# Routing stage of an attention and expert kernel: VectorE's order over the four quarters of the tokens

## Chip, cores and metric

The kernel runs on one core of a Trainium2 chip. The metric is the device time of one execution in microseconds (us), taken as the median of several runs. The engines of the core are called here TensorE (PE), VectorE (DVE), ScalarE (ACT), GpSimd (POOL) and SyncE (SP); each works through an instruction queue of its own, in order, and they meet through semaphores.

## What is computed

The input is `x`, 4096 tokens of 256 channels in float32, and a sparse adjacency matrix. The reference, cut to what matters:

```python
# x: (4096, 256), adj: (4096, 4096) bool, about 2 in 4096 set
x = x + gnn(layernorm(x), adj, Wq, Wk, Wv)      # masked attention over the neighbours
xn = layernorm(x)
probs = softmax(xn @ W_router)                   # 8 experts
topk_p, topk_i = top_k(probs, 2)                 # the best two of each token
combine = one_hot(topk_i) * topk_p / topk_p.sum()
for e in range(8):                               # W1[e]: 256 x 1024, W2[e]: 1024 x 256
    out += combine[:, e] * (relu(xn @ W1[e] + b1[e]) @ W2[e] + b2[e])
x = x + out
```

The part of concern here is the one between attention and experts: adding the attention result to `x`, the second layernorm, the router's logits, the choice of two experts for each token, and the sorting of the normalized token rows into one region of a DRAM buffer for each expert.

## The kernel before

The kernel has three stages. Attention goes over 32 tiles of 128 tokens and ends at about 420 us of the trace. Routing goes over the same 32 tiles in four quarters of 8 tiles (`QT = 8`), from about 422 to 542 us. The expert stage then reads sorted rows in tiles of 256 (`T`), runs both matrices of one expert after the other on TensorE, and adds each result to the output; it lasts to the end of the span.

In routing each quarter passes these steps. The order of the work on an engine is the order in which its instructions are written; between engines only the semaphores named here set it.

- VectorE, `measure(q, b)` (line 821): for each of 8 tiles it adds the attention result to `x_all` (line 826), takes statistics (lines 830, 833), then adds epsilon for the whole quarter (line 843, gives `var_ready`), waits for ScalarE's square root (`std_ready`), takes the reciprocal (line 845), refines it and ends with line 852 (gives `norm_ready`).
- ScalarE, `route(q, b)` (line 1389): the square root (line 1391), then, when `norm_ready` and `xg_free` allow, 8 activations that write the normalized rows to `xg` (line 1396), with 8 copies of transposed tiles between them (line 1402), and the copy of the quarter's logits (line 1404, gives `lg_ready`). The square root of the next quarter stands behind that copy in ScalarE's queue. An activation table load stands ahead of the root in the first of the two quarters of the loop body.
- TensorE, `route(q, b)` (line 1187): transposes of `xg` (line 1193), the router's matmuls (line 1202), and, when VectorE has given `oh_ready`, two matmuls that rank the tokens within their expert (lines 1209 and 1210, give `rank_ps`). The ranks stand ahead of the next quarter's transposes.
- VectorE, `route(q, b)` (line 861): starts with line 871 after `lg_ready`; takes both maxima and their experts, waits for `rank_ps`, and computes the row of each token in its expert's region (line 897, gives `placed`). It keeps the running end of each expert's rows in `row_end`, so the routes run in the order of the quarters.
- GpSimd, `scatter(q, b)` (line 498): waits for `placed`, `xg_ready` and `extras_ready` and issues 16 indirect DMAs (line 504), one for each of 8 tiles and both experts, from `xg` to the buffer `expert_in`. 64 in all. Before the first of them it splits the first expert's weights (`split_first`, line 487).
- SyncE: stores `x_all` of each quarter after its measure (`store_x2`, line 372), loads the second expert's weights between the stores of quarters 1 and 2 (`load_weights`, line 375), and gives `xg_free` when the scatters of the quarter two before have landed. `xg`, `mv2` and `rs2` have two buffers, `b` = quarter modulo 2. After all 64 scatters it loads the first expert tile (`load_tile`, line 402).

VectorE writes out its order by hand. Before, quarter 0 is measured first, and then each route stands behind the measure of the next quarter, the middle part as a `Fori` loop that runs once. Inside the loop a wait on a register's value is followed by an instruction that advances a counter (`wait_alone`, line 320).

Of the kernel before, what the change touches and what calls it, by code (L numbers as in the profile page):

```python
# [44 lines left out]
NT = N // P  # L45
CC = C // P
HC = H // P
QT = 8
# [21 lines left out]
def attention_and_experts(nc, x, adj, Wq, Wk, Wv, Wr, W1, b1, W2, b2, out):  # L70
# [11 lines left out]
    with ctx:  # L82
# [237 lines left out]
        def wait_alone(eng, what, value):  # L320

            eng.wait_ge(what, value)
            if not isinstance(value, int):
                eng.sem_inc(passed[eng.engine], 1)
# [229 lines left out]
        def _(dve):  # L554
# [251 lines left out]
            def row(a, t):  # L806
                return a[:, bass.ds(t, 1), :].rearrange("p a c -> p (a c)")
# [13 lines left out]
            def measure(q, b):  # L821

                for u in range(QT + 2):
                    if u < QT:
                        t = q * QT + u
                        dve.scalar_tensor_tensor(row(x_all, t), row(z_all, t), rl[:, 0, bass.ds(t, 1)], row(x_all, t),
                                                 ALU.mult, ALU.add).then_inc(x2_ready, 1)
                    if 1 <= u <= QT:
                        wait_alone(dve, x2_ready, q * QT + u)
                        dve.bn_stats(st2[:, u - 1, :], row(x_all, q * QT + (u - 1))).then_inc(ln2_step, 1)  # L830
                    if u >= 2:
                        wait_alone(dve, ln2_step, q * (QT + MEASURE) + u - 1)
                        dve.bn_aggr(mv2[:, b, u - 2, :], st2[:, u - 2, :]).then_inc(mv_ready, 1)
                k = [QT]

                def step(ins):
                    k[0] += 1
                    ins.then_inc(ln2_step, 1)
                    wait_alone(dve, ln2_step, q * (QT + MEASURE) + k[0])
                wait_alone(dve, mv_ready, q * QT + QT)  # L840
                mean, var = mv2[:, b, :, 0], mv2[:, b, :, 1]
                r, r_r, v = rs2[:, b, 0], rs2[:, b, 1], rs2[:, b, 2]
                dve.tensor_scalar(v, var, EPS, None, ALU.add).then_inc(var_ready, 1)
                dve.wait_ge(std_ready, q + 1)
                step(dve.reciprocal(r, r))

                step(dve.tensor_tensor(r_r, r, r, ALU.mult))
                step(dve.tensor_tensor(r_r, r_r, v, ALU.mult))
                step(dve.tensor_scalar(r_r, r_r, -0.5, 1.5, ALU.mult, ALU.add))
                step(dve.tensor_tensor(r, r, r_r, ALU.mult))  # L850
                step(dve.tensor_tensor(rs2[:, b, 3], mean, r, ALU.mult))
                dve.tensor_scalar(rs2[:, b, 4], rs2[:, b, 3], -1.0, None, ALU.mult).then_inc(norm_ready, 1)
                assert k[0] == QT + MEASURE

            def by_expert(a):
                return a.unsqueeze(1).to_broadcast([P, QT, E])

            def by_token(a):
                return a.unsqueeze(2).to_broadcast([P, QT, E])

            def route(q, b):

                k = [0]

                def step(ins):
                    k[0] += 1
                    ins.then_inc(route_step, 1)
                    wait_alone(dve, route_step, q * ROUTE + k[0])
                wait_alone(dve, lg_ready, q + 1 + 1)
                wait_alone(dve, xg_free, q + 1)  # L870
                dve.tensor_copy(xg[:, b, :, TOK].bitcast(I32), tok_i[:, bass.ds(q * QT, QT)])
                for c in range(2):
                    step(dve.tensor_reduce(m12[:, c], lg[:, c], AX.X, ALU.max))
                    step(dve.tensor_tensor(cand[:], lg[:, c], by_token(m12[:, c]), ALU.is_equal))
                    step(dve.scalar_tensor_tensor(cand[:], cand[:], -float(E), by_expert(iota_f[:, 0]), ALU.mult, ALU.add))
                    step(dve.tensor_reduce(e12[:], cand[:], AX.X, ALU.min))
                    step(dve.tensor_tensor(oh[:, c], cand[:], by_token(e12[:]), ALU.is_equal))
                    if c == 0:
                        dve.tensor_scalar(xg[:, b, :, FIRST], e12[:], float(E), None, ALU.add)
                        step(dve.scalar_tensor_tensor(lg[:, 1], oh[:, 0], NEG, lg[:, 0], ALU.mult, ALU.add))  # L880
                dve.tensor_tensor(oh[:, 2], oh[:, 0], oh[:, 1], ALU.add).then_inc(oh_ready, 1)
                step(dve.tensor_copy(row_end[:, 0], row_end[:, 1]))
                dve.tensor_tensor(xg[:, b, :, LESS:CX], m12[:, 1].unsqueeze(2).to_broadcast([P, QT, CX - LESS]),
                                  m12[:, 0].unsqueeze(2).to_broadcast([P, QT, CX - LESS]), ALU.subtract).then_inc(extras_ready, 1)

                wait_alone(dve, rank_ps, q + 1)
                step(dve.tensor_copy(cnt[:, 0], psR[:, 1].rearrange("p (t e) -> p e t", e=E)))
                step(dve.tensor_tensor_scan(cnt[:, 1].rearrange("p e t -> p (e t)"), same_e[:].rearrange("p e t -> p (e t)"),
                                            cnt[:, 0].rearrange("p e t -> p (e t)"), 0.0, ALU.mult, ALU.add))
                step(dve.tensor_tensor(row_end[:, 1], cnt[:, 1, :, QT - 1], row_end[:, 0], ALU.add))  # L890
                step(dve.tensor_tensor(cnt[:, 2], cnt[:, 1], cnt[:, 0], ALU.subtract))
                step(dve.tensor_tensor(cand[:], cnt[:, 2].rearrange("p e t -> p t e"), psR[:, 0].rearrange("p (t e) -> p t e", e=E), ALU.add))
                step(dve.tensor_tensor(cand[:], cand[:], by_expert(row_end[:, 0]), ALU.add))
                for c in range(2):
                    step(dve.tensor_tensor(z[:, c], oh[:, c], cand[:], ALU.mult))
                step(dve.tensor_reduce(posq[:], z[:], AX.X, ALU.add))
                dve.tensor_copy(pos[:, b], posq[:]).then_inc(placed, 1)
                assert k[0] == ROUTE, k[0]


            measure(0, 0)
            with dve.Fori(0, NT // QT // 2 - 1) as i:
                measure(i * 2 + 1, 1)
                route(i * 2, 0)
                measure(i * 2 + 2, 0)
                route(i * 2 + 1, 1)
            measure(NT // QT - 1, 1)
            route(NT // QT - 2, 0)
            route(NT // QT - 1, 1)

            dve.tensor_copy(plan[:, 2], row_end[0:1, 1]).then_inc(ends_known, 1)

# [548 lines left out]
```

## Time and profile before

| | |
|---|---|
| median of three runs | 1002.48 us (999.99, 1002.48, 1002.50) |
| the profiled execution | 1002.19 us |
| its span, first to last instruction | 1000.5 us |
| mean granted TensorE clock | 0.864 of full speed |
| busy over the span: PE, DVE, ACT, POOL | 739.6, 601.1, 455.7, 443.0 us |
| routing, first to last `x_all` sum on VectorE | 421.8 to 476.3 us |
| scatters of line 504 | 64, the first at 454.6, the last at 537.8 us |

The profile is of one execution. Each row of its views has a start or a busy time in microseconds; a single instruction's mean in the group view is in nanoseconds. What stands in square brackets behind an instruction is the idle time of its engine just before it and the engine and line that ended it; that releaser is inferred from semaphore events, so where the named engine had long been done it was another. The chain of waits is followed back from the last instruction of the stretch.

### The profile page before, as it was taken

The page shows a single profiled execution, that of the slowest core. Times are in us where ns is not written, and L with a number is a line of the kernel's source. Part 1 is how long each engine was busy: PE and PEld are TensorE (multiplying, and loading weights), DVE is VectorE, ACT ScalarE, POOL GpSimd, SP SyncE. Part 2 cuts the span into 40 slices and gives each one's busy share as a digit, 9 for nine tenths or more (in the row PEclk, how much of TensorE's full clock was granted, in tenths as well). Part 3 has the DMA queues.
Part 4 walks back from the last instruction along what each step waited for, and adds up shares of the span by engine and source line. Part 5 has one row for each costly group of instructions (what it writes and reads, how often), then busy time and mean ns, then how long its engine had stood idle before and what let it go on. Part 6 is the DMA issues. An engine that isn't in the chain of part 4 may idle for free.

```text
span 1000.5 us, 23493 instructions
## 1 busy us (share of the span) xinstructions
PE 739.6 (74%) x6471; PEld 664.8 (66%) x6473; DVE 601.1 (60%) x2055; ACT 455.7 (46%) x1281; POOL 443.0 (44%) x498
## 2 busy tenths in 40 slices
PE   1478888888864022644531999999999999999994
PEld 1367777777752022534431998989988988899894
DVE  8545555555544643887330857667676766685654
ACT  3445555555540011032311566565555555566653
POOL 2266666666630431066774233343434333434343
PEclk8569999999997566855555999999999999999997
DMA  9844424441100000153463232314242424212121
GB/s 295 263 121 119 114 54 106 119 116 30 37 18 6 20 0 0 59 167 107 157 224 105 90 119 89 105 54 137 68 139 67 146 66 143 76 51 69 45 69 39
DMA packets 88555, 95.37 MB, mean 95 GB/s; under 512 B 10522, under 2 KB 77602, under 8 KB 88380
## 3 DMA queue, kind: packets, MB, share of 16 engines
q1 hardware_dynamic: 69836, 60.40, 20.5%
q0 software_dynamic: 18672, 34.44, 10.9%
q8 instruction: 18, 0.29, 0.1%
q14 instruction: 29, 0.24, 0.1%
HBM read 82.64 MB, written 28.87 MB: 111 GB/s over the span
## 4 chain that ended last, share of the span: by engine, by line
PE 35%; DVE 21%; issue 17%; POOL 10%; DMA 8%; ACT 8%; DVEq 1%; POOLq 1%; ACTq 0%; SPq 0%
PE psE L1250 9%; POOL expert_in L504 6%; DMA acc<-out,tok_next 4%; DVE prod L644 4%; PE psH L1239 4%; PE psH L1241 4%; PE psH L1240 4%; PE psE L1252 4%; ACT diag L1319 3%; DVE vals L622 2%; POOL out L529 2%; PE psY L1088 2%; PE psX L1226 1%; ACT masks L1326 1%; POOL nbr L469 1%
## 5 line engine op out<-in xcount | busy, mean ns | idle before, releaser
L1428 ACT ACTIVATE z_all<-psH,b1T 128x256 f32<-128x256 f32 x296 | 142.3, 481 | 162.2 <-PE psH L1241 162.2
L459 POOL DMA_INDIRECT nbr<-xn_rows,idx x160 | 160.6, 1004 | 119.1 <-DVE idx L634 75.6
L1250 PE MATMUL psE<-w_parts,h_hi 128*128 128x512 f32 x552 | 209.9, 406 | 3.8 <-DVE h_lo L991 3.2
L1239 PE MATMUL psH<-x_hi,w_hi 128*128 128x256 f32 (+1 forms) x592 | 166.4, 281 | 11.3 <-issue 7.8
L991 DVE TENSOR_TENSOR h_lo<-z_all,h_hi 128x256 fp32r<-128x256 f32 x296 | 122.8, 425 | 82.9 <-ACT h_hi L1429 82.9
L1241 PE MATMUL psH<-x_hi,w_lo 128*128 128x256 f32 (+1 forms) x592 | 166.3, 281 | 0.0
L1240 PE MATMUL psH<-x_lo,w_hi 128*128 128x256 f32 (+1 forms) x592 | 166.1, 281 | 0.0
L1252 PE MATMUL psE<-w_parts,h_lo 128*128 128x256 f32 x552 | 155.1, 281 | 0.0
L1429 ACT ACTIVATE h_hi<-psH,b1T 128x256 fp32r<-128x256 f32 x296 | 141.8, 479 | 0.0
L529 POOL DMA_INDIRECT out<-y_out,tok_now x74 | 78.9, 1067 | 114.0 <-DVE y_out L967 102.6
L1239 PEld LDWEIGHTS psH<-x_hi,w_hi 128*128 128x128 f32 x592 | 112.7, 190 | 22.2 <-issue 14.3
L1250 PEld LDWEIGHTS psE<-w_parts,h_hi 128*128 128x128 f32 x552 | 104.0, 188 | 21.4 <-issue 6.1
L1241 PEld LDWEIGHTS psH<-x_hi,w_lo 128*128 128x128 f32 x592 | 112.9, 191 | 0.0
L1240 PEld LDWEIGHTS psH<-x_lo,w_hi 128*128 128x128 f32 x592 | 112.8, 191 | 0.0
L1088 PEld LDWEIGHTS psY<-diag,nbr 128*128 128x128 f32 x640 | 84.7, 197 | 32.1 <-ACT diag L1319 29.4
L1088 PE MATMUL psY<-diag,nbr 128*128 128x128 f32 x640 | 90.0, 298 | 21.1 <-ACT diag L1319 21.1
L1252 PEld LDWEIGHTS psE<-w_parts,h_lo 128*128 128x128 f32 x552 | 104.5, 189 | 0.0
L520 POOL DMA_INDIRECT acc<-out,tok_next x74 | 76.8, 1038 | 48.4 <-POOL tok_next L515 33.7
L504 POOL DMA_INDIRECT expert_in<-xg,pos x64 | 62.9, 983 | 34.3 <-issue 18.9
L622 DVE MAX8 vals<-masks 128x8 f32<-128x512 bf16 x32 | 22.2, 695 | 82.3 <-ACT masks L1326 82.3
L644 DVE CUSTOM_DVE_ANT_0 prod<-q_sb,nbr 128x256 f32<-128x256 f32 x160 | 57.7, 420 | 16.8 <-DMA nbr<-xn_rows,idx 16.8
L525 POOL COPY tok_now<-tok_next 128x2 uint32<-128x2 uint32 x37 | 8.3, 225 | 101.4 <-DMA acc<-out,tok_next 101.4
(290 smaller groups left out, 1281.0 us busy)
## 6 DMA issues: line engine op xcount, KB each, us to landing
adj_in<-in_adj SPq DMA_DIRECT2D x8, 2048.0 KB
w_raw<-in_L_ffn_W SPq DMA_DIRECT2D x16, 1024.0 KB, 5.7
x_in<-expert_in SPq DMA_DIRECT2D x38, 260.0 KB
x_all<-in_x SPq DMA_DIRECT2D x4, 1024.0 KB, 9.0
xn_rows<-z_all SPq DMA_DIRECT2D x4, 1024.0 KB
out<-x_all SPq DMA_DIRECT2D x4, 1024.0 KB, 4.9
nbr<-xn_rows,idx POOLq DMA_INDIRECT x176, 2.4
expert_in<-pad_row SPq DMA_DIRECT2D x8, 260.0 KB, 3.2
```

Source lines behind the costliest of these rows:

```text
L459: pool.indirect_dma_start(nbr[:, u * K + k, :], None, xn_rows, bass.IndirectOffsetOnAxis(ap=idx[:, u, k:k + 1], axis=0), bounds_check=ROW0 ...
L504: pool.indirect_dma_start(expert_in, bass.IndirectOffsetOnAxis(ap=pos[:, b, c, u:u + 1], axis=0), xg[:, b, u, :], None).then_inc(scattered ...
L529: pool.indirect_dma_start(out, bass.IndirectOffsetOnAxis(ap=tok_now[:, q:q + 1], axis=0), y_out[:, q, :], None, bounds_check=N - 1, oob_is ...
L991: dve.tensor_tensor(h_lo[:, hc, :], h_f[:, hc, :], h_hi[:, hc, :].bitcast(F32), ALU.subtract).then_inc(hl_ready, 1)
L1088: last = pe.matmul(psY[:, c * P:(c + 1) * P], nbr[:, u * K + k, c * P:(c + 1) * P], diag[:, u % 2 * K + k, :], start=(k == 0), stop=(k == ...
L1239: pe.matmul(psH[:, hc % 4, cols], w1_hi[:, b, k, m], x_hi[:, k, cols], start=(k == 0), stop=False)
L1240: pe.matmul(psH[:, hc % 4, cols], w1_hi[:, b, k, m], x_lo[:, k, cols], start=False, stop=False)
L1241: last = pe.matmul(psH[:, hc % 4, cols], w1_lo[:, b, k, m], x_hi[:, k, cols], start=False, stop=(k == CC - 1))
L1250: pe.matmul(psE[:, q, :], h_hi[:, hc, m], w2_parts[:, b, hc].rearrange("p s c -> p (s c)"), start=(hc == 0), stop=False)
L1252: last = pe.matmul(psE[:, q, 0:C], h_lo[:, hc, m], w2_parts[:, b, hc, 0, :], start=False, stop=(hc == HC - 1))
L1428: act.activation(h_f[:, hc, :], psH[:, hc % 4, 0:T], ACT.Relu, bias=b1T[:, e * HC + hc:e * HC + hc + 1])
L1429: act.activation(h_hi[:, hc, :], psH[:, hc % 4, 0:T], ACT.Relu, bias=b1T[:, e * HC + hc:e * HC + hc + 1]).then_inc(hf_ready, 1)
```

## The change

Only VectorE's program changes. The functions `measure` and `route` stay as they are; the sequence of their calls is written out without a loop, and its order is another.

```diff
             measure(0, 0)
-            with dve.Fori(0, NT // QT // 2 - 1) as i:
-                measure(i * 2 + 1, 1)
-                route(i * 2, 0)
-                measure(i * 2 + 2, 0)
-                route(i * 2 + 1, 1)
-            measure(NT // QT - 1, 1)
-            route(NT // QT - 2, 0)
-            route(NT // QT - 1, 1)
+            route(0, 0)
+            measure(1, 1)
+            measure(2, 0)
+            route(1, 1)
+            measure(3, 1)
+            route(2, 0)
+            route(3, 1)
```

With `NT // QT // 2 - 1` = 1 the order was: measure 0, measure 1, route 0, measure 2, route 1, measure 3, route 2, route 3. It becomes: measure 0, route 0, measure 1, measure 2, route 1, measure 3, route 2, route 3. Two calls change places: route 0 and measure 1. In the unrolled form the quarter numbers are constants, so the waits are on constants and the counter instructions behind them fall away.

## Rows read from the trace of the kernel before

**Rows 1.** The chain of waits, 405 to 560 us: shares by line.

```profile
by line: POOL expert_in L504 37.9%; issue 16.1%; PE psL L1202 4.4%; PE codes L1165 4.0%; PE psXT L1193 3.7%; DMA expert_in<-xg,pos 3.2%; PE psT L1165 2.5%; DVE x_all L826 2.4%; PE psK L1165 2.2%; PE psH L1239 1.9%; DMA x_in<-expert_in 1.8%;
```

**Rows 2.** Groups by line, 421 to 538 us: xcount | busy us, mean ns | idle before, releasers.

```profile
L504 POOL DMA_INDIRECT expert_in<-xg,pos x64 | 62.9, 983 | 34.3 <-issue 18.9 <-ACT xg L1396 15.4
```

**Rows 3.** GpSimd in order of time, 330 to 560 us: start, duration, instruction [idle before].

```profile
454.61 1.23 POOL L504 DMA_INDIRECT expert_in<-xg,pos  x1 [13.12 <-ACT xg L1396]
...
474.69 0.97 POOL L504 DMA_INDIRECT expert_in<-xg,pos  x1 [0.30 <-issue]
...
495.05 0.97 POOL L504 DMA_INDIRECT expert_in<-xg,pos  x1 [0.30 <-issue]
498.33 0.96 POOL L504 DMA_INDIRECT expert_in<-xg,pos  x1 [2.31 <-ACT xg L1396]
...
537.79 0.97 POOL L504 DMA_INDIRECT expert_in<-xg,pos  x1 [0.30 <-issue]
```

**Rows 4.** The chain of waits piece by piece, 535 to 549 us: start, duration.

```profile
537.79 2.45 DMA expert_in<-xg,pos
...
542.22 2.78 DMA x_in<-expert_in
```

**Rows 5.** VectorE in order of time, 415 to 560 us.

```profile
429.34 0.20 DVE L845 RECIPROCAL rs<-rs 128x8 f32<-128x8 f32 x1 [0.28 <-ACT rs L1391]
...
445.01 0.20 DVE L845 RECIPROCAL rs<-rs 128x8 f32<-128x8 f32 x1 [2.09 <-ACT rs L1391]
...
446.34 0.17 DVE L871 COPY xg<-tok_i 128x8 int32<-128x8 int32 x1
...
453.24 0.18 DVE L897 CAST pos<-posq 128x16 uint32<-128x16 f32 x1
453.33 0.87 DVE L826 SCALAR_TENSOR_TENSOR x_all<-z_all,rl,x_all 128x256 f32<-128x256 f32 x2
...
459.84 0.33 DVE L843 TENSOR_SCALAR rs<-mv 128x8 f32<-128x8 f32 x1
462.73 0.20 DVE L845 RECIPROCAL rs<-rs 128x8 f32<-128x8 f32 x1 [2.57 <-ACT rs L1391]
...
490.16 0.17 DVE L871 COPY xg<-tok_i 128x8 int32<-128x8 int32 x1
...
497.07 0.17 DVE L897 CAST pos<-posq 128x16 uint32<-128x16 f32 x1
508.96 0.17 DVE L871 COPY xg<-tok_i 128x8 int32<-128x8 int32 x1 [11.72 <-ACT lg L1404]
```

**Rows 6.** ScalarE in order of time, 418 to 560 us.

```profile
444.66 0.21 ACT L1404 COPY lg<-psL 128x64 f32<-128x64 f32 x1 [1.13 <-PE psL L1202]
...
446.66 1.58 ACT L1396 ACTIVATE xg<-x_all,rs 128x256 f32 x3 [1.68 <-DVE rs L852]
...
460.76 0.21 ACT L1404 COPY lg<-psL 128x64 f32<-128x64 f32 x1 [1.14 <-PE psL L1202]
461.20 1.28 ACT L1391 ACT_TABLE_LOAD   x1 [0.22 <-issue]
...
477.48 1.58 ACT L1396 ACTIVATE xg<-x_all,rs 128x256 f32 x3 [14.78 <-SPq L389]
...
488.48 0.21 ACT L1404 COPY lg<-psL 128x64 f32<-128x64 f32 x1 [1.14 <-PE psL L1202]
...
497.72 1.58 ACT L1396 ACTIVATE xg<-x_all,rs 128x256 f32 x3 [8.91 <-SPq L389]
```

**Rows 7.** TensorE in order of time, 418 to 560 us.

```profile
449.68 0.66 PE L1209 MATMUL psR<-oh,tri 128*128 128x64 f32 x2 [5.06 <-DVE oh L881]
```

**Rows 8.** SyncE's queue in order of time, 400 to 560 us.

```profile
442.22 1.85 SPq L378 DMA_DIRECT2D w_raw<-in_L_ffn_W  x2
```

**Rows 9.** One line, the scatters of line 504: time from issue to landing.

```profile
DMA to landing us min/median/max: 2.4/2.6/8.0
```

**Rows 10.** Busy time by stretch: us, engines busy (x), PEclk, DMA share, GB/s.

```profile
446.00:472.00 26.00, 11.91 (x56) 11.31 (x56) 19.72 (x90) 8.65 (x19) 13.43 (x14) 0.50 0.42 147
```

## Prediction

> **What bounds the kernel now.** I went from the whole to the stretch that the diff touches. The chain of waits from 405 to 560 us gives 37.9% of that stretch to the scatters of line 504 and the next entry only 4.4% [rows 1]. The groups of instructions from 421 to 538 us say why: 64 scatters, 983 ns each, 62 of them preceded by nothing but about 0.3 us of "issue", two by a real wait [rows 2]. From the 33rd (498.33) to the 64th (537.79) they come every 39.46 / 31 = 1.273 us [rows 3], so once the first quarter is routed GpSimd's queue sets the pace, and the stage ends with the landing of the 64th: 2.45 us to land, then SyncE, then the first expert tile's load at 542.22 [rows 4].
>
> The reader should see two things in the two real waits. First, the view names ACT xg as the releaser, but all activations of quarter 0 were long done at 454.61. What came just before is VectorE's last instruction of route (line 897): it starts at 453.24, the first scatter at 454.61, 1.37 us later; for quarter 2 it is 497.07 and 498.33, 1.26 us [rows 3, 5]. So GpSimd waits for **placed**, which VectorE gives. Second, three quarters never starve it, since their `placed` is there before the preceding 16 scatters end. What the change is worth is therefore read from one question for each quarter: is `placed` there when GpSimd has finished the quarter before?
>
> **The change part by part.** Nothing is added or removed. The loop had one trip, so the same four measures and four routes run; only route(0) and measure(1) change places, and so measure(1) and measure(2) now stand in a row, with no route between them. The instructions that advance a counter behind waits on register values go away in the unrolled part; route(2), which was outside the loop, takes 6.91 us to line 897 (490.16 to 497.07) and route(0), which was inside, 6.90 (446.34 to 453.24) [rows 5], so I cost them at zero, with 0.3 us either way.
>
> *Route(0) earlier.* Before, VectorE is held at line 845 of measure(1) until ScalarE has copied quarter 0's logits (444.66) and taken the square root behind it; it starts route(0) at 446.34 [rows 5, 6]. Now it waits for the logits alone. Their copy starts 11.00 us after the quarter's first activation (477.48 to 488.48), and for quarter 3 that makes 497.72 + 11.00 = 508.72, with route starting at 508.96 [rows 5, 6], so route follows the copy's start by 0.24 us. Route(0) starts at 444.90, 1.44 us earlier, takes the same 6.90 us to line 897 (446.34 to 453.24) and gets there at 451.80. The first scatter moves from 454.61 to 453.17.
>
> *Measure(1) later.* It starts 0.09 us after line 897 starts (453.24, 453.33), so at 451.89. Its cost is that of measure(2) of before, 453.33 to 459.84 = 6.51 us to line 843 [rows 5] and which ran beside scatters as measure(1) now does. Line 843 at 458.40; the root is idle work for ScalarE now, so line 845 follows as in quarter 0, after 0.17 us of its own and 0.28 of idle time: 458.85. The first activation of xg comes 1.65 us after line 845 (445.01 to 446.66): 460.50. The logits' copy 11.00 later: 471.50. Queued behind this on ScalarE is the root of quarter 2.
>
> *Measure(2), ahead of route(1) as before, but now starting when quarter 1 has only just been measured.* Measure(2) reaches its line 843 by 460.18 + 6.51 = 466.7 and stands at line 845 for ScalarE, which is in quarter 1 until 471.50, then reloads its table and takes the root. Before, line 845 of that quarter came 1.97 us after the logits' copy (460.76 to 462.73): now 473.47. Behind that waiting instruction stands route(1), and behind route(1)'s `placed` the scatters 17 to 32. Route(1) starts 1.33 us after line 845 (445.01 to 446.34) at 474.80, line 897 at 481.70, the 17th scatter 1.26 us later at **483.0**. It was at 474.69 + 1.27 = 475.96.
>
> Scatters 1 to 16, shifted as they are, use 21.35 us (454.61 to 475.96), so GpSimd would be ready for the 17th at 474.5. It stands idle for 8.5 us: the only place where the change costs.
>
> ScalarE's table reload is one place where the skill is weighed. The row shows the load at 461.20 lasting 1.28 us, and line 845 starting at 462.73 [rows 5, 6], so nothing but the load and the root lies between. The Trainium skill, page "ScalarE: Activation LUTs", section "What ACT_TABLE_LOAD costs", gives some 1.28 us for the load plus about 1.38 us of drain. By the row the sum stays at +5.5; with the page's drain beside it, it would be +6.9.
>
> *The later quarters.* Quarter 2's activations need the 16th scatter landed (xg_free) and TensorE's ranks of quarter 1 out of its queue. The ranks start 3.34 us after route begins (446.34 to 449.68) [rows 5, 7], so at 478.14, and the logits' copy 11.08 after them (449.68 to 460.76): 489.2. Quarter 2's line 897 is at about 489.2 + 0.36 + 1.33 + 6.90 = 497.8 while scatters 17 to 32 occupy GpSimd until 483.0 + 16 x 1.273 = 503.4: the moved ranks cost nothing, covered by 5.6 us less 1.3 of latency. The wait of 2.0 us that stood before the 33rd scatter (495.05 + 1.27 to 498.33) disappears: **-2.0**.
>
> Quarter 3 is the tight one. Its activations follow the 32nd scatter's start by 2.67 us (495.05 to 497.72). The 32nd is now at 483.0 + 19.1 = 502.1; activation 504.8, logits 515.8, route 516.0, line 897 at 522.9, the 49th scatter at 524.2, while the queue would have been free at 502.1 + 17 x 1.273 = 523.7. So **+0.5** here; 0 if the 1.26 us of latency is hidden under running scatters, +0.8 if it is 1.37 and route takes 0.2 more. The 64th is at 524.2 + 19.1 = 543.3 against 537.79.
>
> Sum: -1.4 (earlier start) + 8.5 (hole before the 17th) - 2.0 (wait before the 33rd) + 0.5 = **+5.5 us**, bounds +5.0 and +5.8. The plan of the tiles and the eight pad writes hang on route(3), 7 us later than before, but 16 scatters and their landing still follow it. Everything after 542 us is the same program shifted. The profiled execution took 1002.19 us with a span of 1000.5; it stands 0.3 under the median of 1002.48, so no correction: 1002.19 + 5.5 = **1007.7**.
>
> **The rivals.**
> *Covered (1002.2 to 1005).* The stage's end hangs on something else, or the expert stage gives the shift back. For it: one of three runs of the kernel before is 2.5 us under the other two, for no reason the profile shows. Against: in the chain nothing but 1.98 us of SyncE's own instructions lies between the 64th landing (537.79 + 2.45) and the tile's load (542.22) [rows 4].
>
> *Slower still, by the scatters themselves (about 1008.8).* The 2 MB of expert 1's weights leave SyncE after store_x2(1), at 442.22 before [rows 8] and at about 458 now, in the midst of scatters 1 to 16, and both measures run beside them too. The first scatter of before took 1.23 instead of 0.97 us [rows 3], and one landing took 8.0 us [rows 9]. If all 16 cost 1.53 apart and the last landed after 8.0: 453.2 + 15 x 1.53 + 8.0 = 484.1, logits 495.1, line 897 503.7, the 33rd scatter at 505.0 against 503.4, which leaves +1.1 at the end over my sum, since the 0.5 before the 49th is then covered. Smaller disturbances fall into the hole.
> The Trainium skill ("SBUF — State Buffer", section "A bandwidth-pool intuition that's wrong (but worth ruling out)") makes such a stall a lock by VectorE on the descriptor writer, of 620 ns turning into some 3100. The mean of 983 ns over 64 scatters, many beside VectorE, doesn't show that here [rows 2].
>
> *Table reload with a drain (1009.1).* The reload of quarter 2 stands on the path now, with 1.4 us more than its old neighbours show. That is the rule of "ScalarE: Activation LUTs" cited above.
>
> *Faster: the quarters shrink (996.2).* TensorE was granted 0.50, its 1.2 GHz level, between 446 and 472 us [rows 10]. If in the new order it stood at 2.4 GHz, at most half of the 11.0 us from activation to logits could go, 5.5 for each quarter (an upper bound: it takes all 11.0 for TensorE's). Twice that before the 17th scatter puts it at 472.0, and the 64th starts 47 x 1.273 = 59.8 later at 531.8: -6.0. It decides from the point where the 17th comes before 478.0 (478.0 + 59.8 = 537.8), 5.0 us earlier than I have it, so 2.5 us out of each quarter's 11. Against: TensorE has longer pauses now than before, and was at the lower level in the shorter ones.
>
> That the order is not what the diff says can be excluded: it is a written sequence on one in-order queue.
>
> **How the numbers follow.** Forecast 0.81, covered 0.10, scatters 0.04, drain 0.02, faster 0.03. A measurement of this kernel can tell about 0.3%, 3 us, from no change. Slower by more: forecast, scatters, drain and a small part of covered, 0.88; within 0.3%: 0.09; faster 0.03. The range takes the bounds +5.0 and +5.8, below them the 2.5 us by which one run of three stood apart and a little of the covered case, above them the scatters and the drain: 1004.5 to 1010.0.
>
> **What would show it.** In the changed kernel's trace: first scatter at 453.2; 17th at 483.0 after an idle time of 8.5; no wait before the 33rd; 0.5 before the 49th; 64th at 543.3; line 845 of quarter 2 idle for 6 to 7 us; expert tile load at 547.7. The prediction is wrong if route(1) starts much before 474, or if the load starts 5 us later and the end doesn't.

## The result and the profile after

The changed kernel takes 1009.38 us (median of 3, 1008.12 to 1009.40) against 1002.48 before; the ratio is 1.0073, 95% interval 1.0047 to 1.0099. Its profiled execution took 1009.40 with a span of 1007.7, against 1002.19 and 1000.5: 7.2 us more. Measured a second time beside other runs (e6 below) the ratio is 1.0063 (1.0046 to 1.0080). The forecast was 1007.7 us, between 1004.5 and 1010.0, slower. Two executions far outside their kernels' others, one of e7 (1189.33 us) and one of e10 (1883.78 us), are left out of the ratios.

GpSimd in order of time in the changed kernel, the rows that answer to [rows 3]: the 1st, 16th, 17th, 32nd, 33rd, 48th, 49th and 64th scatter.

```profile
454.26 1.23 POOL L504 DMA_INDIRECT expert_in<-xg,pos  x1 [12.73 <-issue]
...
474.65 0.97 POOL L504 DMA_INDIRECT expert_in<-xg,pos  x1 [0.30 <-issue]
484.40 1.26 POOL L504 DMA_INDIRECT expert_in<-xg,pos  x1 [8.77 <-ACT xg L1395]
...
503.94 0.96 POOL L504 DMA_INDIRECT expert_in<-xg,pos  x1 [0.30 <-issue]
505.20 0.97 POOL L504 DMA_INDIRECT expert_in<-xg,pos  x1 [0.30 <-issue]
...
524.29 0.98 POOL L504 DMA_INDIRECT expert_in<-xg,pos  x1 [0.30 <-issue]
526.04 0.97 POOL L504 DMA_INDIRECT expert_in<-xg,pos  x1 [0.77 <-issue]
...
545.15 0.96 POOL L504 DMA_INDIRECT expert_in<-xg,pos  x1 [0.30 <-issue]
```

The 17th scatter comes after 8.77 us of idle time: that is where the change costs. The wait before the 33rd, 2.31 us in [rows 3], is down to the 0.30 that stands between any two scatters. Before the 49th there are 0.77. Again the view names an activation of ScalarE as the releaser of the 17th, and again what came just before it is VectorE's line 897:

VectorE in order of time in the changed kernel, answering to [rows 5]: start, duration, instruction, idle time before it.

```profile
429.98 0.17 DVE L843 TENSOR_SCALAR rs<-mv 128x8 f32<-128x8 f32 x1
...
445.99 0.17 DVE L871 COPY xg<-tok_i 128x8 int32<-128x8 int32 x1 [11.48 <-ACT lg L1403]
...
452.90 0.17 DVE L897 CAST pos<-posq 128x16 uint32<-128x16 f32 x1
...
459.50 0.33 DVE L843 TENSOR_SCALAR rs<-mv 128x8 f32<-128x8 f32 x1
460.10 0.20 DVE L845 RECIPROCAL rs<-rs 128x8 f32<-128x8 f32 x1 [0.28 <-ACT rs L1390]
...
474.90 0.20 DVE L845 RECIPROCAL rs<-rs 128x8 f32<-128x8 f32 x1 [6.61 <-ACT rs L1390]
...
476.23 0.17 DVE L871 COPY xg<-tok_i 128x8 int32<-128x8 int32 x1
...
483.14 0.17 DVE L897 CAST pos<-posq 128x16 uint32<-128x16 f32 x1
...
524.79 0.17 DVE L897 CAST pos<-posq 128x16 uint32<-128x16 f32 x1
```

ScalarE in the changed kernel, answering to [rows 6]. The diff takes one line out, so the program's later lines are counted one lower: 1395 is line 1396 of before, 1403 is 1404, 1390 is 1391.

```profile
434.74 1.59 ACT L1395 ACTIVATE xg<-x_all,rs 128x256 f32 x3 [4.34 <-DVE rs L852]
...
461.93 1.58 ACT L1395 ACTIVATE xg<-x_all,rs 128x256 f32 x3 [1.86 <-DVE rs L852]
...
472.93 0.21 ACT L1403 COPY lg<-psL 128x64 f32<-128x64 f32 x1 [1.13 <-PE psL L1201]
473.37 1.28 ACT L1390 ACT_TABLE_LOAD   x1 [0.22 <-issue]
...
506.59 1.58 ACT L1395 ACTIVATE xg<-x_all,rs 128x256 f32 x3 [15.61 <-SPq L389]
...
517.59 0.21 ACT L1403 COPY lg<-psL 128x64 f32<-128x64 f32 x1 [1.14 <-PE psL L1201]
```

Read the three together. Route(0) starts 0.25 us after the copy of its logits (445.74 to 445.99), no longer behind a root. Measure(1) ends late, so quarter 1's first activation is at 461.93 where it was at 446.66. Its logits are copied at 472.93. VectorE has been standing at line 845 of measure(2) for 6.61 us (474.90) and has to wait for the table load at 473.37 as well. Only then does it start route(1), at 476.23, and line 897 comes at 483.14, 7.2 us after GpSimd could have issued the next scatter (475.92).

The chain of waits, piece by piece, at the end of the stage, answering to [rows 4]:

```profile
545.15 2.45 DMA expert_in<-xg,pos
...
549.58 2.61 DMA x_in<-expert_in
```

From the 64th scatter to the load of the first expert tile are 4.43 us, as before (537.79 to 542.22). What the stage loses, the end loses.

One execution reached routing later than the other: line 843 of quarter 0 is at 428.90 before (0.45 ahead of the first row of [rows 5]) and at 429.98 after. I therefore count scatters from that line. The 64th comes 537.79 - 428.90 = 108.89 us after it before, and 545.15 - 429.98 = 115.17 after: **+6.28 us**. The ratio of the second measurement gives the same (0.0063 x 1002.2 = 6.3), that of the first 7.3; both intervals hold 6.28. The line stands ahead of everything that the change moves, and other runs below that measure quarter 0 and route it next reach it at 427.36 (e2), 427.90 (e12) and 429.41 (e5), so the lateness isn't counted as the change's.

### The profile page after: what moved, and what is told of

Its sections match the earlier page's. It is cut to its first block, busy times and chain, and to the rows that moved or that the text cites. A ratio compares the mean times of both kernels' runs of the same rounds, so it can differ in the third digit from the quotient of the medians.

```text
span 1007.7 us, 23490 instructions
## 1 busy us (share of the span) xinstructions
PE 740.2 (73%) x6471; PEld 664.5 (66%) x6473; DVE 598.8 (59%) x2055; ACT 455.9 (45%) x1281; POOL 441.4 (44%) x498
## 4 chain that ended last, share of the span: by engine, by line
PE 36%; DVE 22%; issue 16%; POOL 8%; ACT 8%; DMA 7%; DVEq 1%; POOLq 1%; ACTq 0%; SPq 0%
PE psE L1249 9%; PE psH L1238 5%; DVE prod L644 5%; PE psH L1240 4%; PE psH L1239 4%; POOL expert_in L504 4%; DMA acc<-out,tok_next 4%; PE psE L1251 4%; ACT diag L1318 3%; DVE vals L622 2%; POOL out L529 2%; ACT masks L1325 1%; PE psX L1225 1%; POOL nbr L469 1%; PE psY L1136 1%
```

## The experiments

The table gives for every run its ratio to the kernel before on the same chip with its interval, and three things read from its trace: idle time before the 17th and the 33rd scatter, and the 64th scatter counted from line 843 of quarter 0.

| run | ratio (95%) | idle before 17th, 33rd | 64th from line 843 |
|---|---|---|---|
| before | 1 | 0.30, 2.31 | 108.89 |
| changed | 1.0073 (1.0047 to 1.0099) | 8.77, 0.30 | 115.17 |
| changed again (e6) | 1.0063 (1.0046 to 1.0080) | 8.78, 0.30 | 115.21 |
| order of before, no loop (e1) | 0.9997 (0.9988 to 1.0007) | 0.30, 2.33 | 108.82 |
| end of measure(2) behind route(1) (e2) | 1.0041 (1.0028 to 1.0055) | 5.67, 1.06 | 112.42 |
| ScalarE's loop written out (e3) | 1.0044 (1.0029 to 1.0059) | 7.06, 0.30 | 115.43 |
| the same, early load, 4 more bytes (e7) | 1.0016 (1.0006 to 1.0026) | 7.05, 0.30 | 112.97 |
| the same, early load (e10) | 1.0048 (1.0032 to 1.0064) | 7.04, 0.30 | 112.95 |
| alternating order (e5) | 1.0105 (1.0082 to 1.0128) | 6.21, 7.39 | 119.55 |
| every measure cut in two (e4) | 0.9975 (0.9963 to 0.9986) | 0.30, 1.28 | 106.86 |
| the same, three buffers, 4 more bytes (e8) | 0.9911 (0.9895 to 0.9928) | 0.30, 0.30 | 103.91 |
| the same, three buffers (e11) | 0.9946 (0.9930 to 0.9961) | 0.30, 0.30 | 104.19 |
| before, 4 more bytes (e9) | 0.9978 (0.9968 to 0.9988) | 0.30, 1.81 | 109.18 |
| changed, sums with one input (e12) | one execution, 1004.99 us | 8.37, 0.30 | 113.59 |

The theory is that of the prediction: the stage is 64 scatters at GpSimd's pace, plus the times at which it is starved, and the new order starves it because measure(1) comes late and because route(1) stands behind the root of quarter 2.

**The order of before without the loop (e1).**

```diff
             measure(0, 0)
-            with dve.Fori(0, NT // QT // 2 - 1) as i:
-                measure(i * 2 + 1, 1)
-                route(i * 2, 0)
-                measure(i * 2 + 2, 0)
-                route(i * 2 + 1, 1)
-            measure(NT // QT - 1, 1)
...
+            measure(1, 1)
+            route(0, 0)
+            measure(2, 0)
+            route(1, 1)
+            measure(3, 1)
...
```

> The order of before, written out without the loop. Theory (the order costs, the loop doesn't): the time of before within 1 us, 17th scatter following the 16th without a wait, about 21.4 us after the first; a wait of about 2 us before the 33rd. Rival (part of the 7 us, and the 1.0 us by which the changed kernel was late before routing began, comes from the loop being gone): 1 us or more slower than before, with the sums of line 826 starting about 1 us later than at 421.8.

Measured: 0.9997, and the trace's waits are those of before to 0.02 us. So the loop and its counter instructions cost nothing that shows (the interval leaves 1.2 us at most), and the change's 6 us are the order's. The rival falls.

**The changed kernel again (e6)**, unchanged, beside the runs it had to be compared with.

> The changed kernel itself, on the chip of the next three, so that they can be compared with it as well. Theory (the hole before the 17th scatter and 0.5 us before the 49th are all of it): idle time of 8.8 before the 17th, 0.8 before the 49th, 64th scatter 6.3 us later than in the kernel before when both are counted from line 843 of quarter 0; time about 6 us over before. Rival (the 1.0 us by which it came late to routing belongs to the change): again 1 us late at the first sum of line 826, against about 421.8, and 7 us over before.

Measured: 1.0063, idle time before the 17th 8.78 (8.77 the first time), 64th at +6.32. The execution with a profile again came late to routing (line 843 at 430.00), but the ratio is what the stage alone gives, and e2, e5 and e12, which route quarter 0 early too, reach the line sooner. So I count the lateness as an execution's own; why both profiles of this kernel show it stays open.

**Is it the root wait? (e2)** Measure is cut in two, `measure` up to line 843 and `finish` from the wait for `std_ready` on; only measure(2) uses the cut.

```diff
             measure(2, 0)
             route(1, 1)
+            finish(2, 0)
             measure(3, 1)
```

> The changed kernel with measure(2) cut in two: everything up to line 843 stays ahead of route(1), the part from line 845 on goes behind it. Theory (route(1) stood behind the wait for quarter 2's root): route(1) starts 0.24 us after the copy of quarter 1's logits starts, instead of 3.30; the hole before the 17th scatter shrinks by 3.1 from 8.8 to about 5.7 us; the 64th scatter 3.0 us earlier than in the changed kernel, the time about 3 us under it and still 3 to 4 above before. Rival 1 (the hole is all the late measure(1)): no change of the hole. Rival 2 (the root wait explains all of it): the hole is gone, time that of before or less.

VectorE in this run, where line 874 is the first of route, 848 the reciprocal behind the root wait and 900 the line that gives `placed`; below it GpSimd.

```profile
470.55 0.17 DVE L874 COPY xg<-tok_i 128x8 int32<-128x8 int32 x1 [4.88 <-ACT lg L1410]
...
477.46 0.17 DVE L900 CAST pos<-posq 128x16 uint32<-128x16 f32 x1
477.54 0.19 DVE L848 RECIPROCAL rs<-rs 128x8 f32<-128x8 f32 x1
```

```profile
472.02 1.03 POOL L504 DMA_INDIRECT expert_in<-xg,pos  x1 [0.30 <-issue]
478.71 0.96 POOL L504 DMA_INDIRECT expert_in<-xg,pos  x1 [5.67 <-issue]
...
500.31 0.97 POOL L504 DMA_INDIRECT expert_in<-xg,pos  x1 [1.06 <-issue]
```

Route(1) starts at 470.55, 0.25 us after the copy of the logits at 470.30, and the reciprocal that it stood behind comes after it. The hole falls from 8.77 to 5.67, by 3.1 as forecast. Both rivals fall: the wait is a third of the hole, neither none nor all of it. The rest is the late measure(1); e4 below, where measure(1) stands ahead of route(0) again, has no hole. A wait of 1.06 opens before the 33rd instead, since quarter 2's `finish` is late now; net 115.21 - 112.42 = 2.8 us against the 3.0 expected.

**What is the table reload? (e3, e7, e10)**

```diff
-            with act.Fori(0, NT // QT // 2) as i:
-                route(i * 2, 0)
-                route(i * 2 + 1, 1)
+            for q in range(NT // QT):
+                route(q, q % 2)
```

> The changed kernel with ScalarE's loop over the quarters written out, so that the table load ahead of quarter 2's root can go. Theory (what the row shows is all the reload costs): with one load instead of two, line 845 of quarter 2 follows the logits' copy by 0.36 us instead of 1.97, the 17th scatter and the end come 1.6 us earlier. With the page's drain of 1.38 us behind each load, as the rival: 3.0 us earlier. If the load stays, nothing changes.

One of the two loads went, and the hole fell by 1.71. But the remaining load had moved behind line 843 of quarter 0: line 845 follows 843 by 1.79 us there instead of 0.45. What was won before the 17th was lost before the 1st (25.79 from line 843 instead of 24.28), the wait before the 49th grew from 0.77 to 1.23, and the 64th is 0.2 us later than in the changed kernel. The measured ratio, 1.0044, is 2 us better than the trace's 6.5 us; I can't say where those come from. The run doesn't settle what the reload is worth to the time, so it was made again with a square root of a constant ahead of the wait for attention.

> The changed kernel with ScalarE's loop written out as in the run with the late first load, but with one square root of a constant ahead of the wait for attention, so that the load isn't behind line 843 of quarter 0. Theory (the reload costs 1.29 us and the idle time beside it, nothing more): one load before routing, line 845 of quarter 2 0.36 us after the logits' copy, counted from line 843 of quarter 0 the 17th scatter 1.6 us earlier than in the changed kernel, the 64th 1.1 to 1.6 earlier. Rival (a drain of 1.38 us goes with it): 3 us earlier.

The hole is 7.05 and the 64th 2.2 us earlier than in e6, but the ratio is 4.7 us better, which neither theory has room for. The constant's root wrote to a new tile of 4 bytes in each partition. With the result going to a tile that exists:

```diff
+            act.activation(less_mean[:, 0:1], ident[:, 0:1], ACT.Sqrt)
             act.wait_ge(attention_done, 1)
```

> The changed kernel with ScalarE's loop written out and the early table load, its result going to a tile that exists, so that no address moves. Theory (the reload is worth 1.6 us before the 17th scatter, and the rest of the gain seen with the extra tile is the tile's): ratio to before about 1.0040, 64th scatter 1.6 to 2.2 us earlier than in the changed kernel counted from line 843 of quarter 0. Rival: ratio 1.0016, as with the tile.

ScalarE and VectorE in this run (line 1404 the logits' copy, 1391 the root, 845 the reciprocal). There is no load between the two rows of ScalarE.

```profile
471.83 0.21 ACT L1404 COPY lg<-psL 128x64 f32<-128x64 f32 x1 [1.11 <-PE psL L1201]
471.94 0.21 ACT L1391 ACTIVATE rs<-rs 128x8 f32<-128x8 f32 x1
```

```profile
472.19 0.20 DVE L845 RECIPROCAL rs<-rs 128x8 f32<-128x8 f32 x1 [4.85 <-ACT rs L1391]
...
473.54 0.17 DVE L871 COPY xg<-tok_i 128x8 int32<-128x8 int32 x1
```

The reciprocal follows the copy by 0.36 us instead of 1.97 (472.93 to 474.90): 1.61 us, the load of 1.28 and 0.33 of pause and issue. Counted from line 843 the 17th scatter is 1.85 us earlier than in e6 (54.42 to 52.57) and the 64th 2.26, of which 0.3 are a slow scatter fewer behind the 17th. A drain of 1.38 us beside the load would have made it 3.0 before the 17th, so the trace speaks against it. What the Trainium skill, page "ScalarE: Activation LUTs", section "What ACT_TABLE_LOAD costs", adds to the load's own 1.28 us doesn't show here. The Trainium skill gives that sum for a switch to a different set, and the load of quarter 2 is no such switch: quarter 1's root (459.86) ran on the load ahead of quarter 0. But the one load that e3 keeps comes after attention's exponentials, and there too line 845 is only 1.34 us later (1.79 instead of 0.45). Against the second measurement of the changed kernel (1.0063) the ratio of 1.0048 gives 1.5 us; the intervals are too wide to choose between 1.6 and 2.3. The rival's 1.0016 is outside the interval, so it falls.

**Four bytes (e9).** The kernel before with an unused tile:

```diff
         plan = sb("plan", [1, 7, E], I32)
+        unused = sb("unused", [P, 1], F32)
```

> The kernel before with one more tile of 4 bytes in each partition that nothing uses, so that everything allocated behind it lies 4 bytes higher. It asks why the two versions with the early table load, which had such a tile for its result, reached line 843 of quarter 0 some 2.5 to 3.5 us earlier. Theory (the shifted addresses shorten the attention stage): ratio to before 0.9975, line 749 at about 298.7 instead of 301. Rival (ScalarE's changed program or chance did it): ratio 1.000, line 749 at 300.6 to 301.3.

Measured: 0.9978, with the interval clear of 1. The queues of the DMA view between 60 and 280 us (queue, packets, MB, share of 16 engines), first before, then with the 4 bytes:

```profile
q1 hardware_dynamic: 20560, 10.49, 18.6%
```

```profile
q1 hardware_dynamic: 20560, 10.49, 15.8%
```

The same 10.49 MB of adjacency loads need 18.6% of the engines' time before and 15.8% with everything behind `plan` 4 bytes higher. TensorE's longest waits for them, from the view of that tile:

```profile
  PE psT L1060: 19.7, 2
```

```profile
  PE psT L1061: 16.4, 2
```

Line 749 of before is reached at 297.99 instead of 301.29, 3.3 us earlier, and those two waits are 3.3 us shorter. It isn't one execution's accident: the share is 18.5 to 18.7% in all eleven traces without the 4 bytes and 15.8 or 15.9% in the three with them (e7, e8, e9). It has nothing to do with the order, but within the intervals it is what e7 has over e10 (0.0032, 3.2 us) and e8 over e11 (0.0035, 3.5 us); the run itself gives 0.0022, 2.2 us. Without it that gain would have been put down to the wrong edit. Why 4 bytes make the loads cheaper stays open.

**Nothing measured ahead (e5).** Order: measure 0, route 0, measure 1, route 1, measure 2, measure 3, route 2, route 3.

> Order measure 0, route 0, measure 1, route 1, measure 2, measure 3, route 2, route 3: nothing is measured ahead of route(1). Theory: route(1) starts 0.24 us after the logits' copy, so the hole before the 17th scatter is 5.7 instead of 8.8 us, but quarter 2 is only measured then and a second hole of about 8 us opens before the 33rd; 64th scatter 4.0 us later than in the changed kernel, time about 10 over before. Rival (the root wait is the whole loss, and measuring ahead is worth nothing): 3 us faster than the changed kernel.

GpSimd in this run:

```profile
480.77 0.97 POOL L504 DMA_INDIRECT expert_in<-xg,pos  x1 [6.21 <-issue]
...
509.42 0.97 POOL L504 DMA_INDIRECT expert_in<-xg,pos  x1 [7.39 <-ACT xg L1395]
```

The first hole is 6.21 instead of 8.77, the second 7.39 instead of 0.30; 119.55 - 115.21 = 4.3 us later than the changed kernel, 4.0 expected. (The first hole was expected at 5.7; the 17th itself comes where e2 has it, 51.36 and 51.35 from line 843, but two slow scatters fewer stand ahead of it.) So measure(2) ahead of route(1) is worth its wait: it makes the 17th 3.1 us later (54.42 instead of 51.36) and saves 7 before the 33rd. The rival falls.

**Every measure cut in two (e4).** VectorE's order, with `finish` as in e2, against the changed kernel:

```diff
             measure(0, 0)
+            finish(0, 0)
+            measure(1, 1)
             route(0, 0)
-            measure(1, 1)
+            finish(1, 1)
             measure(2, 0)
             route(1, 1)
+            finish(2, 0)
             measure(3, 1)
             route(2, 0)
+            finish(3, 1)
             route(3, 1)
```

> Every measure cut in two at the root. VectorE's order: measure 0 and its end, measure 1 up to line 843, route 0, end of measure 1, measure 2 up to 843, route 1, end of measure 2, measure 3 up to 843, route 2, end of measure 3, route 3. Theory (the stage is 64 scatters of 1.27 us from the first on, plus what starves them; both orders starve them only through the root waits and the late measure): first scatter 1.4 us earlier than before relative to quarter 0's first activation, route(1) done 3 us before the 16th scatter ends, no wait before the 17th, at most 0.5 before the 33rd, 64th scatter 2.6 us earlier than before: about 999.8 us, ratio 0.997. Rival (the quarters slow each other in another way, quarter 1's activations now starting at 453.5 instead of 446.7): a hole of 1 us or more before the 17th or the 49th, time that of before or more.

It is faster than both kernels: 0.9975. Route(0) starts as early as in the changed kernel, 16.0 us after line 843, and quarter 1's activations at 452.97 are early enough. The first hole is gone, and the rival, which had one before the 17th or the 49th, falls. The 64th is 2.0 us earlier than before, not 2.6: the wait before the 33rd is 1.28, where 0.5 had been the most expected. It is the landing of the 16th scatter, 3.5 us where it took 2.6 before: quarter 2's activations start 3.67 us after it (472.54 to 476.21) where 2.79 had been measured before (474.69 to 477.48) [rows 3, 6]. Why it landed later isn't known.

**A third buffer (e8, e11).** The buffer lies over a used part of `z_all`, places have three buffers too, and SyncE frees only for quarter 3; the loops over the quarters are written out. Of the edit:

```diff
-        b2_rows = ...[:, HC * T:HC * T + E * C]...
+        b2_rows = ...[:, 3 * E * C:4 * E * C]...
+        xg_third = z_all[:].rearrange("p t c -> p (t c)")[:, 2048:2048 + QT * CX].rearrange("p (t c) -> p t c", c=CX)
...
-            sp.sem_inc(xg_free, 2)
+            sp.sem_inc(xg_free, 3)
```

> The order with every measure cut in two, with a third buffer for xg (over the used part of z_all) and for the rows' places, ScalarE's, TensorE's and GpSimd's loops over the quarters written out and the early table load. Theory (what is left is the landing of the 16th scatter, which holds back quarter 2's activations): no wait before the 17th, 33rd or 49th; 64 scatters back to back, the 64th 81.0 to 81.6 us after the first (82.6 with two buffers); about 1 us faster than the version with two buffers, ratio to before 0.9965. Rival (GpSimd is not the bound once it is fed, or b2's later load or the DMAs' contention takes it back): ratio 0.9975 or more.

> The split order with three buffers, the early table load's result going to a tile that exists. Theory (5 us are the order's and the third buffer's, the rest was the shift of addresses by 4 bytes): ratio about 0.995. Rival (all 8.8 us are the order's and the buffer's): ratio 0.991.

GpSimd in e11, the version without the 4 bytes; the 16 scatters of the third buffer have `z_all` as their source.

```profile
451.96 1.04 POOL L508 DMA_INDIRECT expert_in<-xg,pos  x1 [10.41 <-DVE pos L903]
...
472.83 0.97 POOL L508 DMA_INDIRECT expert_in<-xg,pos  x1 [0.30 <-issue]
...
493.66 0.96 POOL L508 DMA_INDIRECT expert_in<-z_all,pos  x1 [0.30 <-issue]
...
514.03 0.97 POOL L508 DMA_INDIRECT expert_in<-xg,pos  x1 [0.30 <-issue]
...
533.13 0.96 POOL L508 DMA_INDIRECT expert_in<-xg,pos  x1 [0.30 <-issue]
```

The rows are the 1st, 17th, 33rd, 49th and 64th. No wait anywhere: the 64th starts 81.17 us after the first, where 63 x 1.273 = 80.2 would be without the slow ones. The stage ends 4.7 us earlier than before from line 843, and the ratio is 0.9946, 5.4 us; with the 4 bytes 0.9911. So e11's ratio is the one its theory gives and its rival falls: 3.5 us of e8's 8.9 were the addresses'. e8's own theory had 0.9965, 5.4 us too much: it left the addresses out, and the rest gave 2.9 us over e4 (0.9975) and not 1. Of the 2.67 us by which e11's 64th is earlier than e4's, 1.26 are there at the first scatter (23.02 and 24.28 from line 843), ahead of any use of the third buffer. 0.9 of these are the step from VectorE's last instruction of route to the scatter, 0.45 us here (451.51 to 451.96) and 1.36 in e4 (451.18 to 452.54), and this time the view names VectorE as the releaser. Up to there GpSimd's own program differs in that its loop is written out; no run tests that alone. So the 5 us are not the order's and the third buffer's only, as the theory has it. Among the versions without the 4 bytes this is the fastest, and it is at the bound that 64 scatters set; the rest would have to come from fewer of them or from an earlier first one.

**Slow scatters (e12).** In quarters 1 to 3 the sum of line 826, which reads `z_all` and `x_all`, is replaced, so that the attention result isn't added there:

```diff
-                        dve.scalar_tensor_tensor(row(x_all, t), row(z_all, t), rl[:, 0, bass.ds(t, 1)], row(x_all, t),
-                                                 ALU.mult, ALU.add).then_inc(x2_ready, 1)
+                        if q == 0:
...
+                        else:
+                            dve.tensor_scalar(row(x_all, t), row(x_all, t), 1.0, None, ALU.mult).then_inc(x2_ready, 1)
```

> The changed kernel with the sum of line 826 replaced in quarters 1 to 3 by an instruction with one SBUF input, x_all times 1.0; so the attention result isn't added there. It asks why some scatters take 1.1 to 1.27 instead of 0.97 us beside a measure (4 to 7 of 64, 0.3 us each). Theory (the sum's two SBUF inputs hold up GpSimd's descriptor work): no scatter over 1.0 us behind the first. Rival 1 (the one-input form may run in a fast mode with both ports and block longer): as many slow ones or more, each longer. Rival 2 (another instruction of measure does it): unchanged.

One line's view, the scatters, first the changed kernel, then e12 (duration ns min/median/max):

```profile
L504 POOL DMA_INDIRECT expert_in<-xg,pos x64: 965/969/1269, 454.3 to 545.2; - x64
```

```profile
L504 POOL DMA_INDIRECT expert_in<-xg,pos x64: 967/972/1041, 452.2 to 541.5; - x64
```

Seven of the 64 took 1.12 to 1.27 us in the changed kernel. In e12 the longest, 1.04, is the first, which the theory left out (it takes 1.04 in e8 and e11 too, where no sum runs beside it); behind it none is over 1.0, as the theory has it.

The two engines' rows show when a scatter is hit. First a scatter that was hit in the changed kernel and the sum beside it, then the first scatter of e12 and a one-input sum beside it (line 830 there):

```profile
466.71 1.27 POOL L504 DMA_INDIRECT expert_in<-xg,pos  x1 [0.30 <-issue]
```

```profile
466.69 0.45 DVE L826 SCALAR_TENSOR_TENSOR x_all<-z_all,rl,x_all 128x256 f32<-128x256 f32 x1
```

```profile
452.19 1.04 POOL L504 DMA_INDIRECT expert_in<-xg,pos  x1 [12.71 <-issue]
```

```profile
452.85 0.47 DVE L830 TENSOR_SCALAR x_all<-x_all 128x256 f32<-128x256 f32 x1
```

All seven began while a sum was under way, and the 1st aside, the further the sum had come, the less they lost: the 10th, 0.02 us behind its start, took 1.27, the 20th, 0.17 behind, 1.12. Two more began so and took 0.97: the 8th, 0.02 us before a sum's end, and the 18th, 0.02 behind a sum's start, where the sum took 0.48 instead of 0.45. A sum that began after the scatter lengthened none. So it is the instruction with two SBUF inputs, and not the rest of measure: the statistics (line 830 of the changed kernel, one input) were under way when the scatter of 458.88 began, and it took 0.97. Whether the one-input form would do it isn't shown, since no scatter of e12 begins while such a sum is under way. The Trainium skill, page "SBUF — State Buffer", section "SBUF: two separate sides", has VectorE instructions with two SBUF inputs contend with GpSimd instructions that read SBUF; the runs agree for the indirect DMA, with 0.3 us for a scatter that is hit.

VectorE is held up too, and more in instructions with one SBUF input. In the changed kernel line 843 of quarter 1 took 0.33 instead of 0.17 us, and line 849, further down in measure, 0.35; both have one SBUF input.

```profile
458.88 0.97 POOL L504 DMA_INDIRECT expert_in<-xg,pos  x1 [0.30 <-issue]
460.15 0.96 POOL L504 DMA_INDIRECT expert_in<-xg,pos  x1 [0.30 <-issue]
```

```profile
460.74 0.35 DVE L849 TENSOR_SCALAR rs<-rs 128x8 f32<-128x8 f32 x1
```

Each began 0.6 us into a scatter and ended with it, 0.02 us before. The multiplications of lines 847 and 848 between them, with two SBUF inputs, took 0.17. In all traces the rows of lines 843, 849 and 852 (whatever their number there) took 0.28 to 0.41 us when they began 0.53 to 0.66 us into a scatter, and 0.17 when they began 0.05 to 0.5 into it. Why is not shown. So there were 2.43 us from the start of line 843 to the first activation (459.50 to 461.93). In e12 these were 2.09, but not for the one-input sum: its two lines began at another point of a scatter, and instead its sums were held, one for 0.47 us (the row above) where others took 0.25.

## Why the prediction was right

*The bound and the way to read it* held: in the runs without the 4 bytes the time follows the 64th scatter to within 1.0 us, whichever order feeds it, except in e3, where the two are 2.1 us apart. The sentence that three quarters never starve GpSimd was wrong, though: its own [rows 3] have 2.31 us before the 33rd, and the sum rightly took that wait off. That the named releaser was not the real one held too; `placed` to first scatter is 1.36 (452.90 to 454.26) and 1.26 us (483.14 to 484.40).

*Route(0) earlier*, -1.44: the first scatter comes 24.28 us after line 843 instead of 25.71, -1.43.

*Measure(1) later*: 6.52 us to line 843 as forecast (452.98 to 459.50). Then the step was 0.34 too short: 2.43 instead of 0.45 + 1.65 = 2.10 us from line 843 to the first activation. Measure(1) now ends beside the scatters, and lines 843 and 849 were each held by one, 0.16 and 0.18 us; the rows that the price was taken from had no scatter beside them. The hold was there to be seen: line 843 of quarter 2 took 0.33 before as well [rows 5]. This is the first term that was mis-sized.

*The added wait*: line 845 1.97 us after the logits' copy, as forecast; route(1) 1.33 and line 897 6.91 behind it. The hole was put at 8.5 and is 8.77 with its 0.30, so 8.47. That it fits so closely is luck: the late measure(1) made it 0.34 longer, and scatters 1 to 16 took 21.66 us instead of the 21.35 counted, since five of them were hit by a sum and not four, which made it 0.31 shorter. e2 shows that 3.1 of the hole are the wait for the root, e10 that 1.6 of these are the reload. The drain, to which the prediction gave a chance of 0.02, isn't there.

*The wait before the 33rd*: gone, -2.0, as forecast. Quarter 2's ranks cost nothing.

*Quarter 3*: scatters 17 to 32 took 19.54 us from first to last start, not 19.1, since two of them were hit by the sums of measure(3): the second mis-sized term, 0.44. The wait before the 49th was 0.47 over the usual 0.30, forecast 0.5.

The sum was +5.5 and the stage gave 6.28; the two terms are 0.34 + 0.44 = 0.78, the whole difference. The terms as they are printed add up to 5.6; the times behind them give 5.5. That the profiled execution is 7.2 us longer and not 6.3 is its later arrival at routing, 1.1 us. No term had that, and the range held it only because its upper side was kept for the scatters and the drain. In the rival "by the scatters themselves" the mechanism is real, but what counts of it sits beside measure(3), behind the hole, where the prediction did not look. "Covered" and "faster" did not occur: from 446 us to the end of the stage TensorE's granted clock was 0.50, its 1.2 GHz level, after as before.

## What to carry to other kernels

In a pipeline of quarters over several in-order queues, ask of each new order when the slowest queue's next batch is released, and follow the whole loop that releases it: here VectorE's order decided through ScalarE's root when GpSimd would be fed. If an instruction has to wait for another engine in the middle of a function, cut the function there: the early part can run ahead, the late part can stand behind work that doesn't need it, and that was worth more than either order of whole functions tried against the kernel before. Before a small gain is put down to an edit, look whether the edit moved an address or a table load as well.

## What was not expected of the hardware

- Shifting all later tiles by 4 bytes in each partition made the 2 MB adjacency loads 15% cheaper in the DMA engines' time (18.6% to 15.8% of it for 10.49 MB) and the kernel before 0.22% faster (0.9978, 0.9968 to 0.9988). Which tile's address does it was not tried.
- A reload of the activation table took 1.28 us with no drain beside it: taken off the path it was worth 1.61 us at line 845.
- A VectorE sum with two SBUF inputs that is under way when GpSimd begins to issue an indirect DMA lengthens that issue from 0.97 to as much as 1.27 us. The other way round it was VectorE's instructions with one SBUF input that were held: they took 0.33 and 0.35 instead of 0.17 us when they began 0.6 us into an issue.
- Between VectorE's last instruction of route and the first scatter lay 1.36 us in the changed kernel and 0.45 us in e11, where GpSimd's loop is written out. Which edit of e11 does it was not tried.
